# 128 moving columns for the column sums, VectorE sums for the early scales, and x first in the queue

**Trace summary.** How to read it: one execution, slowest core, us unless ns; L and a number is a source line. 1 busy time by engine, 2 the same in 40 slices (tenths; PEclk the granted TensorE clock), 3 DMA queues, 4 the chain that set the end, 5 groups by cost and what they waited for, 6 DMA issues and landing times.

```text
span 223.3 us, 3998 instructions; the slowest of 8 cores (220.8 to 223.3 us)
## 1 busy us (share of the span) xinstructions
PE 216.2 (97%) x1366; PEld 185.5 (83%) x1366; DVE 146.7 (66%) x384; ACT 110.6 (50%) x253; POOL 0.9 (0%) x8
## 2 busy tenths in 40 slices
PE   6999999999999999999999999999999999989985
PEld 6999899999999999987877767776777777766865
DVE  2325866785787669834667757875868876755551
ACT  5022544544554354543666655665656665525420
POOL 1000000000000000000000000000000000000000
PEclk9999999999999999988999999999999999999999
DMA  5988979999986891096135689849747822313001
GB/s 106 325 286 301 320 243 264 303 241 278 349 262 222 283 309 77 1 270 200 50 94 164 144 270 369 244 147 359 151 105 193 307 62 83 94 50 121 21 0 47
DMA packets 17011, 43.07 MB, mean 193 GB/s; under 512 B 2144, under 2 KB 2656, under 8 KB 16352
## 3 DMA queue, kind: packets, MB, share of 16 engines
q1 hardware_dynamic: 16704, 42.30, 62.1%
q10 hardware_dynamic: 288, 0.52, 1.0%
HBM read 42.55 MB, written 0.26 MB: 192 GB/s over the span
## 4 chain that ended last, share of the span: by engine, by line
PE 83%; DMA 6%; DVE 4%; SPq 3%; issue 1%; ACT 1%; DVEq 0%; ACTq 0%
PE bank L819 20%; PE bank L761 19%; PE bank L756 11%; PE bank L874 10%; PE bank L845 6%; DMA lora_col<-lora_w 6%; PE bank L866 6%; PE bank L856 3%; PE bank L969 2%; SPq L227 1%; PE bank L909 1%; PE bank L890 1%; SPq L211 1%; PE bank L898 1%; DVE work L589 1%
## 5 line engine op out<-in xcount | busy, mean ns | idle before, releaser
L819 PE MATMUL bank<-w_hi,hcat 128*128 128x512 f32 x128 | 46.2, 442 | 0.3 <-DVE v L603 0.3
L761 PE MATMUL bank<-hcat,w_hi 128*128 128x256 f32 x240 | 44.8, 287 | 0.5 <-DVE w_lo L496 0.5
L761 PEld LDWEIGHTS bank<-hcat,w_hi 128*128 128x128 f32 x240 | 37.2, 191 | 0.7 <-issue 0.7
L761 PE MATMUL bank<-hcat,w_lo 128*128 128x256 f32 x120 | 33.9, 283 | 0.0
L756 PE MATMUL bank<-h,w_raw 128*128 128x128 f32 x256 | 31.2, 275 | 0.0
L756 PEld LDWEIGHTS bank<-h,w_raw 128*128 128x128 f32 x256 | 30.1, 192 | 0.1
L874 PE MATMUL bank<-wo_raw,oT 128*128 128x512 f32 x58 | 29.7, 594 | 0.0
L819 PEld LDWEIGHTS bank<-w_hi,hcat 128*128 128x128 f32 x128 | 24.4, 193 | 5.3 <-DVE v L603 0.7
L589 DVE CUSTOM_DVE_ANT_0 work<-bank,rk 128x256 f32<-128x256 f32 x32 | 13.6, 424 | 20.0 <-PE bank L845 17.2
L819 PE MATMUL bank<-w_lo,hcat 128*128 128x512 f32 x64 | 25.9, 405 | 0.0
L395 ACT ACTIVATE work<-bank 128x256 f32<-128x256 f32 x32 | 12.3, 383 | 26.0 <-PE bank L856 26.0
(11 more groups left out here) (132 smaller groups left out, 274.6 us busy)
## 6 DMA issues: line engine op xcount, KB each, us to landing
w_raw<-wq SPq DMA_DIRECT2D x16, 512.0 KB, 6.3
wv_raw<-wv SPq DMA_DIRECT2D x32, 256.0 KB, 6.9
wo_raw<-wo SPq DMA_DIRECT2D x32, 256.0 KB, 4.0
w_raw<-wk SPq DMA_DIRECT2D x14, 512.0 KB, 7.1
w_raw<-wmod_late SPq DMA_DIRECT2D x4, 1024.0 KB, 7.4
wv_raw<-wmod_early SPq DMA_DIRECT2D x4, 512.0 KB, 8.7
w_raw<-wk SPq DMA_DIRECT2D x4, 256.0 KB, 13.2
w_raw<-w_ffn SPq DMA_DIRECT2D x1, 1024.0 KB, 9.7
```

The costliest lines, as they stand in the source:

```text
L761: last = mm(k_place(n), lhs[:, s, n % 2, k, :], hcat[:, k, rhs], start=k == 0 and i == 0, stop=k == KT - 1 and i == 2)
L819: last = mm(v_bank[t][:, :], hcat[:, k, lhs], rhs[:, s], start=k == 0 and i == 0, stop=k == KT - 1 and i == 2)
```

**Timings so far.**

- time, median of 3 runs: 225.89 us (225.62 to 227.37)
- the profiled execution's own time: 225.09 us
- span of its slowest core (core 0): 223.3 us
- spans of cores 0 to 7: 223.3, 220.8, 222.0, 221.5, 223.0, 222.3, 221.5, 222.5 us
- granted clock, mean of cores 0, 4 and 7: 0.992 each
- granted clock, mean of the other cores: 1.000 each
- TensorE busy: 216.2 us (97%)
- VectorE busy: 146.7 us (66%)
- ScalarE busy: 110.6 us (50%)
- bytes read: 42.55 MB, 192 GB/s over the span

**Reference program.**

```python
mod = (silu(c) @ wmod).reshape(4, 6, 1, 512)
sa, ca, ga, sb, cb, gb = (mod[:, i] for i in range(6))
ga, gb = signed_floor(ga, 0.25), signed_floor(gb, 0.25)   # size at least 0.25, sign kept
h = layernorm(x) * (1 + ca) + sa
q, k = rms_norm(h @ Wq + bq, gq), rms_norm(h @ Wk + bk, gk)  # norm over all 4096 columns
v = h @ Wv + bv
x = x + ga * (softmax(q k^T / sqrt(128)) v @ Wo + bo)        # 32 heads of 128
h = layernorm(x) * (1 + cb) + sb
x = x + gb * (h @ W.T + bias + lora(h))
```

**Patch.** The chunks 1 to 3 of the early modulation have their scale columns weighed and summed over the four blocks by VectorE, and TensorE takes one product with a matrix of ones where it took four. The sums of squares and the second modulation move a 128-column matrix of ones instead of one column of it, into wider places in PSUM, of which one column is read; the second modulation is spread over two steps of the attention. TensorE does the transposes of x ahead of chunk 1. x is loaded by SyncE's queue behind c, and vec and lora_w by ScalarE's.

```diff
+        scale_acc = [work[:, i * P:(i + 1) * P] for i in range(2)]
...
-        mod2_place = t_bank[(MOD2_STEP + 1) % 2][:, 0:2 * KT]
+        mod2_place = [bank[2 + (MOD2_STEP + 1 + m) % 2] for m in range(2)]
...
             sp.dma_start(c_sb[:, :], c_col).then_inc(c_in, 16)
+            for t in range(TT):
+                sp.dma_start(x_sb[:, t, :], x[t * P:(t + 1) * P, :]).then_inc(x_in[t], 16)
             load_mod1(0)
             load_mod1(1)
             load_mod1(2)
             load_mod1(3)
             load_stream(0)
             load_stream(1)
-            sp.dma_start(vec[:, :, :], vecs).then_inc(small_in, 16)
             load_stream(2)
             load_stream(3)
-            sp.dma_start(lora_col[:, 0:1], lora_w).then_inc(small_in, 16)
...
         @block.scalar
         def _(act):
-            for t in range(TT):
-                act.dma_start(x_sb[:, t, :], x[t * P:(t + 1) * P, :]).then_inc(x_in[t], 16)
+            act.dma_start(vec[:, :, :], vecs).then_inc(small_in, 16)
+            act.dma_start(lora_col[:, 0:1], lora_w).then_inc(small_in, 16)
...
+            def weigh_scale(i, k):
+
+                acc, tile = scale_acc[i % 2], mod_w1[:, i, k, P:2 * P]
+                if k == 0:
+                    dve.wait_ge(mod1_in[i], 16)
+                    after(dve, mod1_mm, i - 1 if i > 2 else 0)
+                    ins = nc.vector.tensor_scalar(acc, tile, silu[:, 2, 0:1], None, ALU.mult)
+                else:
+                    dve.wait_ge(mod1_weighed, KT * (i - 1) + k)
+                    ins = nc.vector.scalar_tensor_tensor(out=acc, in0=tile, scalar=silu[:, 2, k:k + 1], in1=acc, op0=ALU.mult, op1=ALU.add)
+                ins.then_inc(mod1_weighed, 1)
+
             for i in range(KT):
+                if i + 1 < KT:
+                    for k in range(KT):
+                        weigh_scale(i + 1, k)
                 modulation1(i)
...
-            nc.vector.tensor_scalar(rms[:, 0], rms_bank[:, 0:TT + 1], 1.0 / INNER, RMS_EPS, ALU.mult, ALU.add).then_inc(rms_var, 1)
+            sums = rms_bank[:, 0:(TT + 1) * P].rearrange("p (a q) -> p a q", q=P)[:, :, 0]
+            nc.vector.tensor_scalar(rms[:, 0], sums, 1.0 / INNER, RMS_EPS, ALU.mult, ALU.add).then_inc(rms_var, 1)
...
             def mod1_columns(i):
                 pe.wait_ge(mod1_in[i], 16)
                 after(pe, mod1_ready, 2 * (i - 2) + 2)
-                for m in range(2):
+                for m in range(2 if i == 0 else 1):
                     for k in range(KT):
                         last = mm(mod_bank[i % 2][:, m * P:(m + 1) * P], mod_w1[:, i, k, m * P:(m + 1) * P],
                                   silu[:, 2, k:k + 1].to_broadcast([P, P]), start=k == 0, stop=k == KT - 1)
+                if i:
+                    pe.wait_ge(mod1_weighed, KT * i)
+                    last = mm(mod_bank[i % 2][:, P:2 * P], scale_acc[i % 2], ones[:], start=True, stop=True)
                 last.then_inc(mod1_mm, 1)
...
             mod1_columns(0)
-            mod1_columns(1)
             pe.wait_ge(xn_ready, TT)
...
             last.then_inc(xT_mm, 1)
+            mod1_columns(1)
             mod1_columns(2)
             mod1_columns(3)
...
-            def mod2_columns():
+            def mod2_columns(m):
                 pe.wait_ge(mod2_weighed, 4 * KT)
-                pe.wait_ge(pT_copied, MOD2_STEP + 2)
-                for m in (L_SB, L_CB):
-                    for k in range(KT):
-                        i = (m - L_SB) * KT + k
-                        last = mm(mod2_place[:, i:i + 1], mod_acc[:, m, k * P:(k + 1) * P], ones[:, 0:1], start=True, stop=True)
+                pe.wait_ge(pT_copied, MOD2_STEP + m - L_SB + 2)
+                for k in range(KT):
+                    last = mm(mod2_place[m - L_SB][:, k * P:(k + 1) * P], mod_acc[:, m, k * P:(k + 1) * P], ones[:], start=True, stop=True)
                 last.then_inc(mod2_mm, 1)
...
             def sum_squares(i, blocks):
 
                 for j, block in enumerate(blocks):
-                    last = mm(rms_bank[:, i:i + 1], block, ones[:, 0:1], start=j == 0, stop=j == len(blocks) - 1)
+                    last = mm(rms_bank[:, i * P:(i + 1) * P], block, ones[:], start=j == 0, stop=j == len(blocks) - 1)
                 return last
```

More of the change, by code:

```diff
@@ L168, in adaln_block @@
         var_ready, root_ready, xn_ready = sem("var_ready"), sem("root_ready"), sem("xn_ready")
-        mod1_mm, mod1_ready, xT_mm, h_ready, h_hi, h_lo = (
-            sem("mod1_mm"), sem("mod1_ready"), sem("xT_mm"), sem("h_ready"), sem("h_hi"), sem("h_lo"))
+        mod1_weighed, mod1_mm, mod1_ready, xT_mm, h_ready, h_hi, h_lo = (
+            sem("mod1_weighed"), sem("mod1_mm"), sem("mod1_ready"), sem("xT_mm"), sem("h_ready"), sem("h_hi"), sem("h_lo"))
         w_hi_done, w_lo_done = sem("w_hi_done"), sem("w_lo_done")
@@ L663, in attention_part, with modulation2 @@
                 nc.vector.tensor_tensor(part, part, x_bo, ALU.add).then_inc(part_ready, 1)
-            def modulation2():
-                dve.wait_ge(mod2_mm, 1)
-                for m in range(2):
-                    nc.vector.tensor_scalar(mod2[:, m], mod2_place[:, m * KT:(m + 1) * KT], float(m), None, ALU.add).then_inc(mod2_ready, 1)
+            def modulation2(m):
+                dve.wait_ge(mod2_mm, m + 1)
+                columns = mod2_place[m][:, :].rearrange("p (k q) -> p k q", k=KT)[:, :, 0]
+                nc.vector.tensor_scalar(mod2[:, m], columns, float(m), None, ALU.add).then_inc(mod2_ready, 1)
             maxima(0)
@@ L707, in _ @@
                     gate_lora()
-                if n == MOD2_STEP + 1:
-                    modulation2()
+                for m in range(2):
+                    if n == MOD2_STEP + m + 1:
+                        modulation2(m)
                 if GATED_WO <= n + 1 < H:
@@ L852, in transposes @@
                         pe.wait_ge(gate_read, m + 1)
-                if n == MOD2_STEP + 3:
-                    pe.wait_ge(mod2_ready, 2)
+                for m in range(2):
+                    if n == MOD2_STEP + m + 3:
+                        pe.wait_ge(mod2_ready, m + 1)
                 for k in range(TT):
@@ L953, in _ @@
                         sum_gate(m)
-                if n == MOD2_STEP:
-                    mod2_columns()
+                for m in (L_SB, L_CB):
+                    if n == MOD2_STEP + m - L_SB:
+                        mod2_columns(m)
             add_part()
```

**Outcome.** The kernel now needs 0.76% less time.

The changed kernel takes 224.01 us, median of 18 runs (223.26 to 225.83); the kernel before, timed beside it, 225.70 us (18 runs). The ratio is 0.9924, with a 95% interval of 0.9904 to 0.9945: 1.7 us or 0.8% faster. That lies inside the predicted range, 1.0 us above the predicted time, and on the other side of the 1% line from the likeliest of the three chances. The first four experiments further down ran on a chip where every profiled kernel showed a mean granted clock of 0.865 to 0.894 between 24 and 90 us and the kernel before took 234.59 us; their ratios are to that kernel on that chip, and their intervals are wider.

The account below looks back on a forecast made before the run. TensorE was taken to bound the kernel nearly everywhere. The head's 2.0 us plus 0.9 us behind the sums of squares, with 0 for the second modulation, made 2.9 us: 223.0 us, range 221.5 to 225.0.

Parts of the forecast that it names:

- the three chances: For the whole kernel: faster by over 1% 0.62, within 1% 0.33, slower by over 1% 0.05.
- The clock term: Behind the sums of squares: moving 128 columns keeps TensorE's clock up where one-column products let it fall; 0.9 us won.
- The head term: Up to the second pair of keys: shorter early modulation, earlier normalisation and no wait for lora_col; 2.0 us counted.
- I expect h some 1.8 us earlier: Early modulation: 18 TensorE passes (2.1 us) dropped and normalisation ending earlier bring h forward by some 1.8 us.
- ready near 22.0 us: Second pair of keys: TensorE ready near 22.0 us instead of starting it at 24.31, so 2.3 us could be won.
- at most 1.5 us, about what TensorE still spends: Early modulation: VectorE's added work on a chunk takes at most 1.5 us, about TensorE's remaining time on it.
- The wait for lora_col: Second pair of keys, 24.31 us: held by lora_col landing at 21.4 us; sent early, the pair hangs on its weights.
- The other way: Head: x ahead delays modulation and first key weights, TensorE idles, clock falls, 227.5 us; slower by over 1% 0.05.
- The second modulation, forecast at 0: Second modulation: alike in form to the sums of squares but showing no clock drop, so 0 gain.

Follow-up runs that it names:

- The first four experiments: Ratios to the kernel before: sums of squares alone 0.9947; whole change with one-column sums 0.9941, with TensorE doing all scale columns 0.9989; vec and lora_w early alone 1.0014.

**Why the prediction was right in direction and range, and too large.**

**The main cause.** The kernel is faster for two reasons of similar size. First, TensorE's granted clock no longer falls behind the sums of squares: with the sums alone changed to 128 columns, the kernel's ratio was 0.9967 (0.9940 to 0.9994) on one chip and 0.9947 (0.9910 to 0.9984) on another, 0.7 us and 1.2 us. Second, the head (all that runs before the second pair of keys) is shorter, by 1.0 us in the median core; with everything but the wide sums the ratio was 0.9941 (0.9905 to 0.9978). Of the two products of the parts, 0.9967 x 0.9941 = 0.9908 lies inside the interval of the whole (0.9924, 0.9904 to 0.9945) and 0.9947 x 0.9941 = 0.9888 below it; the interval of each part reaches 0.3 to 0.4% to either side, so the two shares are known only roughly. Of the forecast's 2.9 us 1.2 us did not come, and 1.0 us of that is missing in the head.

**The clock term (forecast 0.9 us): right.** The forecast said that one-column products let the clock fall and that 128 columns hold it up for nearly the same time per pass. Both were seen: 2.60 us for the 24 passes either way; a 2 us slice at 0.56 or lower behind the sums on 12 of 24 cores in three profiled kernels with one column, and on none of 40 in five with 128. In 22 timed runs of the kernel before, 93 of 176 cores had a mean clock of 0.992 or 0.985; with the wide sums alone, on the same chip, it was 1 of 96. The lower of TensorE's two levels is 1.2 GHz, and the slice at 0.50 stands at it; what TensorE did just before was move one column per weight load. That form is not always followed by a fall: behind the second modulation's 16 one-column passes the clock stayed at 1.00 on all 32 cores of the four profiled kernels that had them. A core that falls loses 1.5 to 1.6 us up to the attention; the end shows less, since the slowest core without a fall is not far behind (222.3 us against 223.3 in the profile of before). The Trainium skill (TensorE: Matmul & The Clock Gate, Part 1) says that the gate is set by how busy the array has lately been; the trace shows this only in part, as TensorE's rows are 100% busy before and in the slices where the clock falls. In the 18 timed runs of the changed kernel four still had one core with a mean clock of 0.992, and took 224.7 us in the median where the others took 223.8; where in the kernel those cores fell is not known, as they were not profiled.

**The head term (forecast 2.0 us): right in kind, wrong in size, measured 1.0 us.** The step that failed is "I expect h some 1.8 us earlier", and the "ready near 22.0 us" that rests on it. The forecast priced VectorE's work on a chunk at "at most 1.5 us, about what TensorE still spends". The 1.5 us was right (0.3 us and three times 0.36 us, with the copies of the columns 1.49 us), but TensorE spends about 1.2 us, so VectorE, not TensorE, is the slower of the two: where the weights were there, the pace went from 1.87 us a chunk to 1.49, not to 1.2. The chain of three chunks can begin only when VectorE has normalised x and chunk 1's weights are in, which was at 9.9 to 11.1 us; on five of eight cores the weights came last. And the weights came later than before, with x ahead of them in the queue: chunks 2 and 3 landed at 12.6 and 14.0 us in the median core, 1.3 and 1.0 us later (0.2 to 0.8 us later on the two other chips), and on six of eight cores VectorE stood idle for chunk 2, for 0.3 to 1.2 us. The forecast had this delay only as its way to a slower kernel and put nothing for it into the sum. So the queries start 0.6 us earlier, not 1.8.

That VectorE's work is nevertheless what shortens the head was shown by giving the scales back to TensorE with the rest of the change in place: the first query product then started at 17.2 us, against 15.9 us on the same chip with VectorE's sums (and one-column sums of squares), and the ratio was 0.9989 (0.9947 to 1.0030). Two kernels with the modulation and x as before started theirs on that chip at 16.9 and 17.0 us, so x's new place and the earlier transposes gained nothing there by themselves.

**The wait for lora_col: rightly named, but worth nothing alone.** The forecast took the wait for this small load, last in the queue of first weights, as what held the second pair of keys. In the trace of before a median of only about 0.3 us was lost there (7.1 to 8.2 us from first query to that pair, where 7.07 us is the distance without a gap), because TensorE's own work before it was nearly as long. Nor did the pair then hang on its own weights, as forecast: in the changed kernel TensorE stood idle ahead of it for at most 0.06 us on any core. Sending this load and vec (80 KB of small vectors, which the same squares need) early in the kernel before gave a ratio of 1.0014 (0.9975 to 1.0052). Leaving them late in the changed kernel gave 1.0012 (0.9980 to 1.0044): the pair started at 24.8 us instead of 23.05, and no part of the head's gain reached the end. The later start is not all of that loss: the kernel took 226.15 us, and with the wide sums alone, on the same chip, the pair started at 24.6 us and the kernel took 225.04 us. With the loads late 22 of 96 cores had a mean clock of 0.992, with the wide sums alone 1 of 96. So the two parts of the head are worth 1 us together, and neither showed a gain without the other.

**The other way.** A slower kernel was forecast if x, first in the queue, held back the modulation weights. Much of it came: all four chunks landed later, by 0.5 to 1.3 us in the median core, on cores 3 to 6 TensorE waited 0.3 to 1.0 us for chunk 0 near 8.5 us, and VectorE waited for chunk 2 as said. It remained smaller than what was won, and no clock fell in the head. x's new place also gave something back: VectorE had normalised x at 9.9 us in the median core, where it was 11.9 us. What the VectorE sums would gain with x in its old place was not measured, so x's own share of the head is open; so is that of the earlier transposes. The second modulation, forecast at 0, moved the wait behind it from 1.0 us to 0.9 us.

**What to carry to other kernels.**

24 passes whose moving side is one column wide took as long here as 24 of 128 columns (2.60 us), and on 12 of 24 cores the clock fell to half behind them: where an output of equal columns has room in PSUM, the full width is worth trying. When work is taken from the engine that paces a stage, price the stage by the slowest of what remains, from the time at which each input can be there: here VectorE's 1.49 us a chunk from about 10 to 11 us on, with chunk 2 landing 1.3 us later than before, not the 2.1 us taken from TensorE. And look at which small loads an early stage waits for before shortening it; two small loads left behind the first weights, one of them of 0.5 KB, took back all of the 1 us.

**What was not expected of the hardware.**

The half clock also appeared behind a short idle time: with the small loads late, one core of eight fell to 0.54 after 2.2 us without work, in the middle of an otherwise full stage. The idle time alone does not explain it: on another core of the same execution TensorE stood idle for 2.5 us at the same place, and its clock stayed at 1.00. And one chip showed a further level: from 18 us on, mostly before 107 us, the granted clock of the kernels run there stood at 0.81 in some stretches, the same in both cores of a pair (0 and 1, 2 and 3), with one-column and 128-column sums alike; the kernel before took 234.59 us on that chip and 225.70 and 225.91 on others. What set that level off is not known.
